# A two-layer transformer kernel: the second layer's sorted rows in two halves, scattered and loaded apart in the last round, and four result buffers

## Chip, core and metric

The kernel runs on one core of a Trainium2 chip. The metric is the device time of one execution in microseconds (us). Engines: TensorE (PE in the profile, its weight loads PEld), VectorE (DVE), ScalarE (ACT), GpSimd (POOL), and SyncE (SP), which issues DMAs.

## The reference, cut to what matters

The input has 4096 tokens of 128 numbers. Each of two layers adds, to the normed tokens' residual, an attention and a mixture of experts. The part that the change touches is the second layer's expert part and the sum that ends the program:

```python
def _L1_ffn_ref(hidden_states, ln_w, ln_b, router_w, gate_w, up_w, down_w, sh_gate, sh_up, sh_down):
    normed = _layernorm(hidden_states, ln_w, ln_b)
    xf = normed.reshape(-1, h)
    logits = xf @ router_w                       # 8 experts
    top_idx = jnp.argmax(logits, axis=-1)
    top_score = jax.nn.sigmoid(jnp.max(logits, axis=-1))
    def body(acc, ew):
        g, u, d, e = ew
        w = jnp.where(top_idx == e, top_score, 0.0)[:, None]
        xe = xf * w
        return (acc + jax.nn.silu(xe @ g) * (xe @ u) @ d, None)
    routed, _ = jax.lax.scan(body, jnp.zeros_like(xf), (gate_w, up_w, down_w, jnp.arange(E)))
    shared = jax.nn.silu(xf @ sh_gate) * (xf @ sh_up) @ sh_down
    return hidden_states + (routed + shared).reshape(b, s, h)
...
x = x + _L1_attn_ref(xn, ...) + _L1_ffn_ref(xn, ...)
```

Every token goes to one expert. Shared expert, attention (a Laplacian attention with an erf) and residual need all of the token's own row; the routed expert needs only the scaled input `xe`.

## The kernel before

Four stages follow one another. The first is layer 0's attention, in 8 rounds of 512 tokens (to about 1690 us). The second is layer 0's experts, over tiles of 128 sorted rows. The third ("rounds") is all of layer 1 but its routed experts, again in 8 rounds of 512 tokens; each engine runs a hand-written order, `LAYER1`, a table of steps with due times, repeated every `PERIOD1` = 27. The fourth (the "expert stage") is layer 1's routed experts: 40 tiles of 128 sorted rows in `SORT1` = 10 groups of 4 tiles.

Rounds and expert stage are tied by the DRAM tensor `xs1`. A round's rows are built in the tile `xes` (two buffers, 512 tokens each). A row has 260 numbers (`ROW1`): 128 of the scaled input (`xes[..., 0:P]`, written by ScalarE in the step `xes`), 4 that hold the token's number (by VectorE in the step `rank`, which also computes the row's place, `slots1`), and 128 of residual, attention and shared expert summed (by VectorE in the step `fin`, L1709, the round's last). POOL's four `scatter` steps (L695, one for 128 tokens each) write the rows to their places, sorted by expert, and wait for all three:

```python
pool.wait_ge(rows1_ready, r + 1); pool.wait_ge(xes_ready, r + 1); pool.wait_ge(fin_free, r + 1)
```

In the last round a chain of three small `table` steps on PE and VectorE computes which expert and which place in `xs1` each tile has (`expert1_i`, `place1_i`, `tail1_i`). SP writes a tile of zeros behind each expert's rows (L505, 8 DMAs), waits for all scatters and for the tables, and loads six groups (L563, four DMAs of 128 rows for a group) into the tile `zin1`, which has `NZIN1` = 6 buffers; each further group is loaded when the group six before it has been read for the last time. `zin1` lies on memory that the rounds use for `xn1`, `xn1T`, `xfT`, `ls1`, `ls2` and others.

The expert stage on PE, step `s` of 13: four transposes of group `s` (L1249), gate and up products of group `s-1` (L1260, 8 matmuls of 512 columns), transposes of `hm1` of group `s-2` (L1270), and the down product of group `s-3` (L1281). VectorE copies the token numbers (L1717) and the transposed input `xinT1` (L1718), multiplies gate and up (L1725), copies (L1732), and adds the residual half of the row to the product: `y1_tm` (L1738, two buffers, 4 tiles each). POOL writes the result of each tile to the output rows of its tokens with an indirect DMA (L702, four a group). At the end SP waits for the last of them and all engines meet at a barrier.

PE enters the expert stage when the last `fin` (`fin_free`), the tables and the first loaded group are there.

Of the kernel before, what the change touches and what calls it, by code (L numbers as in the profile page):

```python
# [18 lines left out]
P = 128  # L19
# [29 lines left out]

CAP = TOKENS + P  # L50
HEAD1 = P + 4
ROW1 = HEAD1 + P
NZIN1 = 6
TILES0 = TOKENS * TOPK // P + E0
# [110 lines left out]
def build(nc, io, out):  # L165
# [16 lines left out]
    with ctx:  # L182
# [63 lines left out]
        ids_first = sb("ids_first", [P, TT, HEAD1 - P], I32)  # L246
# [9 lines left out]
         place1_i, tail1_i, count1, slots1, choice1, slot1f, tokens1, yg, biasl, w_l1, rows1,  # L256
# [35 lines left out]
             ("slots1", [P, 2, TT], I32), ("choice1", [P, TT], F32), ("slot1f", [P, TT], F32), ("tokens1", [P, TILES1], I32),  # L292
# [5 lines left out]
             ("hm1", [P, 2, 4, 2 * P], F32), ("hmT1", [P, 2, 2 * T], F32), ("y1_tm", [P, 2, 4, P], F32)])  # L298
# [106 lines left out]
        y1_stored = [sem(f"y1_stored{i}") for i in range(2)]  # L405
# [36 lines left out]
        LAP_MU = 0.5 ** 0.5  # L442

# [27 lines left out]
        def _(sp):  # L471
# [103 lines left out]
            for i in range(2):  # L575
                sp.wait_ge(y1_stored[i], 64 * len(range(i, SORT1, 2)))

        @block.gpsimd
        def _(pool):
# [12 lines left out]
            pool.iota(ids_first[:, :, :], [[P, TT], [0, HEAD1 - P]], base=0, channel_multiplier=1)  # L592
# [86 lines left out]
            for what, r, n in order1["POOL"]:  # L679
                if what == "gather":  # L680
                    b, t, k = r % 2, n % TT, n // TT
                    c = t * TOPK + k
                    if n == 0:
                        pool.wait_ge(slots_ready, r + 1)
                        if r >= 2:
                            pool.wait_ge(yg_used, r - 1)
                    pool.indirect_dma_start(  # L687
                        yg[:, b, k, t, :], None, ys0, bass.IndirectOffsetOnAxis(slots0[:, r, c:c + 1], 0),
                        ).then_inc(gathered[b][k // 3], 16)
                elif what == "scatter":  # L690
                    if n == 0:
                        pool.wait_ge(rows1_ready, r + 1)
                        pool.wait_ge(xes_ready, r + 1)
                        pool.wait_ge(fin_free, r + 1)
                    pool.indirect_dma_start(  # L695
                        xs1, bass.IndirectOffsetOnAxis(slots1[:, r % 2, n:n + 1], 0), xes[:, r % 2, n, :], None,
                        ).then_inc(scattered1[r % 2], 16)

            for g in range(SORT1):
                pool.wait_ge(y1_ready, g + 1)  # L700
                for j in range(4):
                    pool.indirect_dma_start(  # L702
                        out.rearrange("b t c -> (b t) c"), bass.IndirectOffsetOnAxis(tokens1[:, 4 * g + j:4 * g + j + 1], 0),
                        y1_tm[:, g % 2, j, :], None, bounds_check=TOKENS - 1, oob_is_err=False).then_inc(y1_stored[g % 2], 16)
# [206 lines left out]
        def _(pe):  # L911
# [331 lines left out]
            for s in range(SORT1 + 3):  # L1243
# [44 lines left out]
        def _(dve):  # L1288
# [310 lines left out]
            for what, r, n in order1["DVE"]:  # L1599
# [55 lines left out]
                elif what == "rank":  # L1655
# [8 lines left out]
                    dve.tensor_scalar(xes[:, b, :, P:HEAD1].bitcast(I32), ids_first[:, :, :], float(T * r), None, ALU.add)  # L1664
# [42 lines left out]
                elif what == "fin":  # L1707
                    dve.wait_ge(side2_full, SIDE2["fin", r, 0] + 1)
                    dve.tensor_tensor(xes[:, b, :, HEAD1:ROW1], acc_all[:, r, :, :], tiles(pair[:, 1, :]), ALU.add)\  # L1709
                        .then_inc(fin_free, 1)  # L1710

            for s in range(SORT1 + 3):
# [84 lines left out]
```

## Time and profile before

| | us |
|---|---|
| median of 3 runs | 2165.09 (2164.91 to 2166.24) |
| profiled execution, its own time | 2164.85 |
| its span in the profile | 2163.1 |
| PE busy in the span | 1892.2 (87%) |
| VectorE, ScalarE, POOL busy | 1346.1, 1126.5, 939.9 |
| first transpose of the expert stage | at 2071.43 |
| last POOL output DMA issued | at 2152.62 |

The span is what the profile shows; the time of the execution has 1.75 us more around it. Starts are counted from the start of the span. "SPq" is the SP sequencer issuing DMAs; "PEclk" is the clock granted to TensorE as a share of full speed.

### The profile page before, as it was taken

Reading aid. Unit: us, or ns where it says so; the run is one execution under the profiler, and the core shown is the slowest. Engines: PE = TensorE matmul, PEld = TensorE weight load, DVE = VectorE, ACT = ScalarE, POOL = GpSimd, SP = SyncE. Lnnn points to the kernel's source line nnn. Section 1 sums busy time; section 2 is a strip of 40 time slices with the busy share of each in tenths; the row PEclk is TensorE's granted clock in tenths of the full one; section 3 lists DMA queues with packets and bytes.
Section 4 is the critical chain, followed back from the end, with each engine's and each line's share of the span. In section 5 each row is a group of like instructions: output and inputs, shape, how many; then the busy total and the mean of one; then the engine's idle time right before and its main releaser. Section 6 shows DMA issues by size and latency. Waiting matters only on the chain.

```text
span 2163.1 us, 29141 instructions
## 1 busy us (share of the span) xinstructions
PE 1892.2 (87%) x9518; PEld 1249.5 (58%) x9518; DVE 1346.1 (62%) x2812; ACT 1126.5 (52%) x1956; POOL 939.9 (43%) x1115
## 2 busy tenths in 40 slices
PE   5999899999989998999899989999998594777776
PEld 3665576556656665666476556656664593444444
DVE  5556755685667567656855685667645244888733
ACT  1455555554545555555555555545546242988721
POOL 4332535254424443353435254515532345777325
PEclk8999999999999999999999999999999797888878
DMA  1000000000000000000000000000004674112131
GB/s 48 1 1 6 1 7 12 8 2 8 12 6 3 10 8 6 3 13 10 1 5 13 8 1 8 13 1 3 8 11 117 186 213 112 52 58 58 51 104 45
DMA packets 81775, 66.70 MB, mean 31 GB/s; under 512 B 11262, under 2 KB 73487, under 8 KB 81626
## 3 DMA queue, kind: packets, MB, share of 16 engines
q1 hardware_dynamic: 63418, 38.13, 6.2%
q0 software_dynamic: 11008, 23.16, 3.5%
q10 hardware_dynamic: 7200, 3.54, 0.6%
q8 instruction: 79, 1.29, 0.3%
q14 instruction: 70, 0.57, 0.1%
HBM read 36.20 MB, written 29.12 MB: 30 GB/s over the span
## 4 chain that ended last, share of the span: by engine, by line
PE 61%; DVE 15%; POOL 11%; issue 7%; SPq 3%; ACT 2%; DMA 1%; POOLq 0%; ACTq 0%; DVEq 0%
PE ring L1008 10%; PE acc L1048 10%; PE ring L1031 8%; POOL yg L687 6%; PE ring L1035 5%; PE ring L1036 5%; PE ring L1037 5%; DVE negmax L1476 5%; PE ring L1011 3%; DVE rot_a L1467 2%; DVE rot_b L1468 2%; PE misc L946 2%; SPq L520 1%; POOL xs L695 1%; PE misc L953 1%
## 5 line engine op out<-in xcount | busy, mean ns | idle before, releaser
L1476 DVE TENSOR_REDUCE negmax<-ring 128x1 f32<-128x512 f32 x1024 | 694.6, 688 | 445.1 <-PE ring L1008 249.8
L749 ACT ACTIVATE probs<-ring 128x512 f32<-128x512 f32 x1024 | 603.8, 597 | 610.0 <-PE ring L1037 409.6
L1008 PE MATMUL ring<-kmask,qrep 96*128 96x512 f32 x1024 | 457.1, 446 | 74.2 <-DVE negmax L1476 72.4
L1031 PE MATMUL ring<-qrep,kmask 128*128 128x512 f32 x1024 | 416.4, 407 | 10.2 <-ACT probs L749 8.8
L1008 PEld LDWEIGHTS ring<-kmask,qrep 96*128 96x128 f32 x1024 | 194.7, 190 | 284.6 <-DVE negmax L1476 155.0
L590 POOL TENSOR_TENSOR pool_spare<-neghalf 128x1 f32<-128x1 f32 x64 | 12.3, 192 | 585.6 <-ACT krep L742 583.3
L636 POOL TENSOR_TENSOR rot_a<-rot_a,rot_b 128x512 f32<-128x512 f32 x128 | 163.5, 1278 | 214.1 <-DVE rot_b L1468 213.6
L1048 PE MATMUL acc<-probs,vext 128*9 128x512 f32 x2048 | 250.9, 608 | 0.0
L1031 PEld LDWEIGHTS ring<-qrep,kmask 128*128 128x128 f32 x1024 | 195.5, 191 | 65.3 <-ACT qrep L758 13.9
L641 POOL TENSOR_TENSOR u_lo<-rot_a,u_hi 128x512 fp32r<-128x512 f32 x128 | 165.5, 1293 | 98.4 <-ACT u_hi L754 98.4
L1011 PE MATMUL ring<-pos_hi,u_hi 128*128 128x512 f32 x512 | 205.4, 401 | 0.0
L1035 PE MATMUL ring<-u_hi,pos_hi 128*128 128x512 f32 x512 | 203.1, 397 | 0.0
L1036 PE MATMUL ring<-u_hi,pos_lo 128*128 128x512 f32 x512 | 202.7, 396 | 0.0
L1037 PE MATMUL ring<-u_lo,pos_hi 128*128 128x512 f32 x512 | 201.5, 394 | 0.0
L630 POOL TENSOR_SCALAR kmask<-krep,headmask 128x512 fp32r<-128x512 f32 x256 | 172.8, 689 | 0.0
L687 POOL DMA_INDIRECT yg<-ys,slots x128 | 137.8, 1077 | 47.8 <-issue 38.7
L659 POOL DMA_INDIRECT xs<-xk,slots x128 | 128.0, 1000 | 48.4 <-issue 30.5
L754 ACT ACTIVATE u_hi<-rot_a 128x512 fp32r<-128x512 f32 x128 | 80.6, 630 | 105.0 <-POOL rot_a L636 105.0
L1048 PEld LDWEIGHTS acc<-probs,vext 128*9 128x9 f32 x2048 | 44.0, 91 | 129.8 <-issue 113.3
L1037 PEld LDWEIGHTS ring<-u_lo,pos_hi 128*128 128x128 f32 x512 | 96.3, 188 | 23.6
L1036 PEld LDWEIGHTS ring<-u_hi,pos_lo 128*128 128x128 f32 x512 | 96.1, 188 | 22.4
L1035 PEld LDWEIGHTS ring<-u_hi,pos_hi 128*128 128x128 f32 x512 | 97.2, 190 | 20.6
(306 smaller groups left out, 2752.1 us busy)
## 6 DMA issues: line engine op xcount, KB each, us to landing
ys<-y_tm SPq DMA_DIRECT2D x40, 256.0 KB, 2.7
zin<-xs SPq DMA_DIRECT2D x120, 64.0 KB, 2.1
zin<-xs SPq DMA_DIRECT2D x40, 130.0 KB, 2.2
zin<-xs ACTq DMA_DIRECT2D x40, 64.0 KB, 2.4
xs<-zeros SPq DMA_DIRECT2D x33, 64.0 KB, 1.6
x_in<-in_x SPq DMA_DIRECT2D x8, 256.0 KB, 2.8
xs<-xk,slots POOLq DMA_INDIRECT x128, 2.3
yg<-ys,slots POOLq DMA_INDIRECT x128, 2.6
```

Of the source, the lines that this page charges most:

```text
L630: ins = pool.tensor_scalar(kmask[:, HG * (g % 3) + h, :], krep[:, :], headmask[:, h:h + 1], 1.0, ALU.mult, ALU.mult)
L641: pool.tensor_tensor(u_lo[:, u_of(g), n, :], rot_a[:, k % 2, :], u_hi[:, u_of(g), n, :].bitcast(F32), ALU.subtract).then_inc(ulo_ready, 1)
L687: pool.indirect_dma_start(yg[:, b, k, t, :], None, ys0, bass.IndirectOffsetOnAxis(slots0[:, r, c:c + 1], 0),).then_inc(gathered[b][k // 3] ...
L749: act.activation(probs[:, i % NPROB, :], ring2[:, i % 2, :], ACT.Exp, scale=float(HD) ** -0.5).then_inc(ring2_free, 1)
L1008: ins = pe.matmul(ring1[:, r % 2, :], qrep[0:96, g % 3, t * P:(t + 1) * P], kmask[0:96, HG * (g % 3) + h, :], start=True, stop=not rel(g))
L1011: ins = pe.matmul(ring1[:, r % 2, :], u_hi[:, u_of(g), h, t * P:(t + 1) * P], pos_hi[:, :], start=False, stop=True)
L1031: ins = pe.matmul(ring2[:, r % 2, :], kmask[:, HG * (g % 3) + h, at_keys], qrep[:, g % 3, :], start=True, stop=not rel(g))
L1035: pe.matmul(ring2[:, r % 2, :], pos_hi[:, at_keys], u_hi[:, u, h, :], start=False, stop=False)
L1036: pe.matmul(ring2[:, r % 2, :], pos_lo[:, at_keys], u_hi[:, u, h, :], start=False, stop=False)
L1037: ins = pe.matmul(ring2[:, r % 2, :], pos_hi[:, at_keys], u_lo[:, u, h, :], start=False, stop=True)
L1048: ins = pe.matmul(acc[32 * h:32 * h + HD + 1, :], vext[:, KIND[g], n, HG * HEADS_OF[g] + h, :], probs[:, (g * 16 + HG * n + h) % NPROB, :] ...
L1476: dve.tensor_reduce(negmax[:, g % 2, t, h:h + 1], ring1[:, r % 2, :], AX.X, ALU.max, negate=True).then_inc(ring1_free, 1)
```

## The change

A row of `xs1` stays 260 numbers long but now is two halves of 130 (`HALF1`): the scaled input with two numbers that hold the token's, and the residual sum with two more. `half_rows` is a view of `xs1` with two rows for each, and `halves1` holds the places in it (twice the slot, plus 0 or 1). In rounds 0 to 6 whole rows are scattered as before. In the last round POOL has four new steps, `heads` (`HEADS1`), which scatter the first halves and wait for the places and the scaled input alone, and its four `scatter` steps move the second halves alone. SP, which so far waited for all scatters, now waits for the readers of the memory under `zin1` (`resid_done`, `ups_free`, `lap_used`) and for the heads, loads the first halves of six groups, then waits for the rests and loads the second halves of the six groups (to `rest1_full`); groups 6 to 9 are loaded as whole rows. VectorE waits for `rest1_full` before the addition of the residual. That addition is now two instructions of two tiles each, each with its own increment of `y1_ready`, POOL waits for each of them ahead of two output DMAs, and `y1_tm` has four buffers (`NY1`).

```diff
-HEAD1 = P + 4
-ROW1 = HEAD1 + P
+HALF1 = P + 2
+ROW1 = 2 * HALF1
 NZIN1 = 6
+NY1 = 4
...
+HEADS1 = (26.7, 30.6, 33.1, 37)
...
         if r == rounds - 1:
+            if engine == "POOL":
+                for n, at in enumerate(HEADS1):
+                    got.append((PERIOD1 * r + at, ("heads", r, n)))
...
-            def load_rows1(s):
+            def load_rows1(s, lo, hi, full):
...
-                    sp.dma_start(zin1[:, s % NZIN1, j, :], xs1[bass.ds(places[j], P), :])\
-                        .then_inc(zin1_full[s % NZIN1], 16)
+                    sp.dma_start(zin1[:, s % NZIN1, j, lo:hi], xs1[bass.ds(places[j], P), lo:hi]).then_inc(full, 16)
...
             for b in range(2):
-                sp.wait_ge(scattered1[b], rounds // 2 * TT * 16)
+                sp.wait_ge(scattered1[b], len(range(b, rounds - 1, 2)) * TT * 16)
             sp.wait_ge(table_dve, 6)
+
+            sp.wait_ge(resid_done, rounds)
+            sp.wait_ge(ups_free, up_turn(rounds - 1, 5) + 1)
+            sp.wait_ge(lap_used, 3 * (rounds - 1) + 2)
+            sp.wait_ge(heads_scattered, TT * 16)
             for s in range(NZIN1):
-                load_rows1(s)
+                load_rows1(s, 0, HALF1, zin1_full[s])
+            sp.wait_ge(rests_scattered, TT * 16)
+            for s in range(NZIN1):
+                load_rows1(s, HALF1, ROW1, rest1_full[s])
             for s in range(SORT1 - NZIN1):
-                sp.wait_ge(y1_ready, s + 1)
-                load_rows1(s + NZIN1)
+                sp.wait_ge(y1_ready, 2 * (s + 1))
+                load_rows1(s + NZIN1, 0, ROW1, zin1_full[s])
...
+                    else:
+                        pool.indirect_dma_start(
+                            half_rows, bass.IndirectOffsetOnAxis(halves1[:, 1, n:n + 1], 0), xes[:, r % 2, n, HALF1:ROW1],
+                            None).then_inc(rests_scattered, 16)
+                elif what == "heads":
+                    if n == 0:
+                        pool.wait_ge(rows1_ready, r + 1)
+                        pool.wait_ge(xes_ready, r + 1)
                     pool.indirect_dma_start(
-                        xs1, bass.IndirectOffsetOnAxis(slots1[:, r % 2, n:n + 1], 0), xes[:, r % 2, n, :], None,
-                        ).then_inc(scattered1[r % 2], 16)
+                        half_rows, bass.IndirectOffsetOnAxis(halves1[:, 0, n:n + 1], 0), xes[:, r % 2, n, 0:HALF1], None,
+                        ).then_inc(heads_scattered, 16)
 
             for g in range(SORT1):
-                pool.wait_ge(y1_ready, g + 1)
                 for j in range(4):
+                    if j % 2 == 0:
+                        pool.wait_ge(y1_ready, 2 * g + j // 2 + 1)
...
                     if g:
-                        pe.wait_ge(y1_ready, g)
+                        pe.wait_ge(y1_ready, 2 * g)
...
+                    if r == rounds - 1:
+                        for h in range(2):
+                            dve.tensor_scalar(halves1[:, h, :], slot1f[:, :], 2.0, float(h), ALU.mult, ALU.add)
...
                 if g >= 0:
+                    if g >= NY1:
+                        dve.wait_ge(y1_stored[g % NY1], 64 * (g // NY1))
+                    if g < NZIN1:
+                        dve.wait_ge(rest1_full[g], 64)
                     dve.wait_ge(y1_full, g + 1)
-                    if g >= 2:
-                        dve.wait_ge(y1_stored[g % 2], 64 * (g // 2))
-                    dve.tensor_tensor(y1_tm[:, g % 2, :, :], tiles(ring1[:, 1, :]), zin1[:, g % NZIN1, :, HEAD1:ROW1], ALU.add)\
-                        .then_inc(y1_ready, 1)
+                    for h in range(2):
+                        dve.tensor_tensor(y1_tm[:, g % NY1, 2 * h:2 * h + 2, :], tiles(ring1[:, 1, :])[:, 2 * h:2 * h + 2, :],
+                                          zin1[:, g % NZIN1, 2 * h:2 * h + 2, HALF1:HALF1 + P], ALU.add).then_inc(y1_ready, 1)
```

POOL's order at the end of the rounds, before: the last rows are the scatters of rounds 6 and 7 (`xs` is `xs1` here, a row of 260 numbers) and the first output DMAs.

```order
L687 DMA yg<-ys,slots_72 128x128 x12
L695 DMA xs<-xes,slots_178 33920x260 [waits fin_free,xes_ready,rows1_ready]
L695 DMA xs<-xes,slots_178 33920x260 x3
L695 DMA xs<-xes,slots_178 33920x260 [waits fin_free,xes_ready,rows1_ready]
L695 DMA xs<-xes,slots_178 33920x260 x3
L702 DMA out<-y_tm,tokens_181 4096x128 [waits y1_ready]
L702 DMA out<-y_tm,tokens_181 4096x128 x3
```

The same place on POOL, after:

```order
L718 DMA xs<-xes,slots_178 33920x260 [waits fin_free,xes_ready,rows1_ready]
L718 DMA xs<-xes,slots_178 33920x260 x2
L729 DMA xs<-xes,halves_179 67840x130 [waits xes_ready,rows1_ready]
L718 DMA xs<-xes,slots_178 33920x260
L729 DMA xs<-xes,halves_179 67840x130 x3
L722 DMA xs<-xes,halves_179 67840x130 [waits fin_free,xes_ready,rows1_ready]
L722 DMA xs<-xes,halves_179 67840x130 x3
L737 DMA out<-y_tm,tokens_182 4096x128 [waits y1_ready]
L737 DMA out<-y_tm,tokens_182 4096x128
L737 DMA out<-y_tm,tokens_182 4096x128 [waits y1_ready]
```

Four half-row scatters stand ahead of the last wait for `fin_free`, one of them ahead of round 6's last scatter; only half rows are left behind that wait.

SP's queue between the zero tiles and the loads of the first group, before (one row for each kind, the first of its kind at that place):

```order
L505 DMA xs<-zeros 128x260
L559 TENSOR_LOAD place_i [waits scattered1_1,table_dve,scattered1_0,zeroed]
L563 ISA
L563 DMA zin_192<-xs 128x260
...
L559 TENSOR_LOAD place_i [waits y1_ready]
```

And after:

```order
L520 DMA xs<-zeros 128x260
L574 TENSOR_LOAD place_i [waits resid_done,ups_free,table_dve,lap_used,scattered1_1,heads_scattered,scattered1_0,zeroed]
L578 ISA
L578 DMA zin_193<-xs 128x130
...
L574 TENSOR_LOAD place_i [waits rests_scattered]
...
L574 TENSOR_LOAD place_i [waits y1_ready]
L578 ISA
L578 DMA zin_193<-xs 128x260
```

The wait for the last round's whole rows is gone from ahead of the loads; 24 loads of half rows (130 numbers) stand ahead of the wait for the rests, 24 more behind it, and the first wait for `y1_ready` comes after all 48.

## Rows read from the trace of the kernel before

**Rows 1.** Page, part 2: busy tenths and PE clock in 40 slices.
```profile
PE   5999899999989998999899989999998594777776
PEclk8999999999999999999999999999999797888878
```

**Rows 2.** Chain that ended last, stretch 2058 to 2075: start, us, what.
```profile
2058.07 1.13 PE pair L1237 x4
2059.22 0.70 DVE xes L1709
...
2060.72 0.96 POOL xs L695
...
2064.51 2.46 DMA xs<-xes,slots
...
2073.94 1.11 PE ring L1249 x4
```

**Rows 3.** Timeline, start of the expert stage: start, us, engine, line [idle before].
```profile
2067.57 14.58 SPq L563 DMA_DIRECT2D zin<-xs  x24
2071.43 1.08 PE L1249 MATMUL ring<-ident,zin 128*128 128x128 f32 x4 [12.25 <-DMA zin<-xs]
2072.55 0.17 DVE L1717 COPY tokens<-zin 128x4 int32<-128x4 int32 x1 [12.65 <-PE ring L1249]
2072.63 0.68 DVE L1718 COPY xinT<-ring 128x512 f32<-128x512 f32 x1
```

**Rows 4.** Timeline, the last round: places, scaled input, scatters, zero tiles, `ls2`'s last reader.
```profile
2035.54 1.13 ACT L857 ACTIVATE xes<-pair,sc 128x128 f32<-128x128 f32 x4
2036.13 0.16 DVE L1665 CAST slots<-slot1f 128x4 int32<-128x4 f32 x1
2038.30 0.96 POOL L695 DMA_INDIRECT xs<-xes,slots  x1 [0.30 <-issue]
2040.31 4.72 SPq L505 DMA_DIRECT2D xs<-zeros  x8
2046.85 1.49 DVE L1699 SCALAR_TENSOR_TENSOR la<-ls,la 128x1280 f32<-128x1280 f32 x1
```

**Rows 5.** Timeline, steady stage: the first result, and group 6's transposes.
```profile
2091.67 0.69 DVE L1738 TENSOR_TENSOR y_tm<-ring,zin 128x512 f32<-128x512 f32 x1 [0.74 <-PE ring L1281]
2104.54 0.60 PE L1249 MATMUL ring<-ident,zin 128*128 128x128 f32 x4
```

**Rows 6.** Timeline, the end: group 7's result, its first output DMA, the last one, the drain.
```profile
2136.97 0.69 DVE L1738 TENSOR_TENSOR y_tm<-ring,zin 128x512 f32<-128x512 f32 x1 [0.74 <-PE ring L1281]
2138.45 0.98 POOL L702 DMA_INDIRECT out<-y_tm,tokens  x1 [1.25 <-DVE y_tm L1738]
...
2152.62 0.98 POOL L702 DMA_INDIRECT out<-y_tm,tokens  x1 [0.30 <-issue]
...
L182 POOLq DRAIN x1: 15303/15303/15303, 2147.5 to 2147.5; - x1
```

**Rows 7.** DMA issues of 64 KB (layer 0), and DMA queue totals, 1688:1694 then 2068:2080.
```profile
1687.57 6.63 SPq L520 DMA_DIRECT2D zin<-xs  x12
zin<-xs SPq DMA_DIRECT2D x11, 64.0 KB, 2.0
q1 hardware_dynamic: 1365, 0.63, 37.3%
q1 hardware_dynamic: 2573, 2.39, 73.0%
```

**Rows 8.** Stretches: busy us (instructions) by engine, then PEclk, DMA share, GB/s.
```profile
2060.00:2064.00 4.00, 0.00 (x0) 0.00 (x0) 0.00 (x0) 0.00 (x0) 2.67 (x3) 0.50 0.18 67
2078.00:2079.00 1.00, 1.00 (x3) 0.42 (x2) 0.00 (x0) 0.50 (x1) 0.00 (x0) 0.65 0.57 154
```

**Rows 9.** Timeline: a POOL DMA beside VectorE's `la` step; an instruction of 256 columns.
```profile
1997.88 1.71 POOL L687 DMA_INDIRECT yg<-ys,slots  x1 [0.30 <-issue]
2033.86 0.62 DVE L1677 SCALAR_TENSOR_TENSOR lz<-ring,biasl 128x256 f32<-128x256 f32 x2 [0.23 <-PE ring L1176]
```

More of the change, by code:

```diff
@@ L245, in build @@
         spare = sb("spare", [P, 1])
-        ids_first = sb("ids_first", [P, TT, HEAD1 - P], I32)
+        ids_first = sb("ids_first", [P, TT, 2 * (HALF1 - P)], I32)
         pool_spare = sb("pool_spare", [P, 1])
@@ L404, in build @@
         zin1_full = [sem(f"zin1_full{i}") for i in range(NZIN1)]
-        y1_stored = [sem(f"y1_stored{i}") for i in range(2)]
+        rest1_full = [sem(f"rest1_full{i}") for i in range(NZIN1)]
+        heads_scattered = sem("heads_scattered")
+        rests_scattered = sem("rests_scattered")
+        y1_stored = [sem(f"y1_stored{i}") for i in range(NY1)]
         xinT1_full = sem("xinT1_full")
@@ L442, in build, with numbers @@
         LAP_MU = 0.5 ** 0.5
+        half_rows = xs1.rearrange("n (h c) -> (n h) c", h=2)
+        def numbers(ap):
+            return ap.rearrange("p t (h c) -> p t h c", h=2)
         def gate_turn(r, j):
@@ L562, in load_rows1 @@
                 for j in range(4):
-                    sp.dma_start(zin1[:, s % NZIN1, j, :], xs1[bass.ds(places[j], P), :])\
-                        .then_inc(zin1_full[s % NZIN1], 16)
+                    sp.dma_start(zin1[:, s % NZIN1, j, lo:hi], xs1[bass.ds(places[j], P), lo:hi]).then_inc(full, 16)
             zero_tails(E1, tail1_i, xs1, ROW1, 2 + E0 + E1, 2)
             for b in range(2):
-                sp.wait_ge(scattered1[b], rounds // 2 * TT * 16)
+                sp.wait_ge(scattered1[b], len(range(b, rounds - 1, 2)) * TT * 16)
             sp.wait_ge(table_dve, 6)
+            sp.wait_ge(resid_done, rounds)
+            sp.wait_ge(ups_free, up_turn(rounds - 1, 5) + 1)
+            sp.wait_ge(lap_used, 3 * (rounds - 1) + 2)
+            sp.wait_ge(heads_scattered, TT * 16)
             for s in range(NZIN1):
-                load_rows1(s)
+                load_rows1(s, 0, HALF1, zin1_full[s])
+            sp.wait_ge(rests_scattered, TT * 16)
+            for s in range(NZIN1):
+                load_rows1(s, HALF1, ROW1, rest1_full[s])
             for s in range(SORT1 - NZIN1):
-                sp.wait_ge(y1_ready, s + 1)
-                load_rows1(s + NZIN1)
-            for i in range(2):
-                sp.wait_ge(y1_stored[i], 64 * len(range(i, SORT1, 2)))
+                sp.wait_ge(y1_ready, 2 * (s + 1))
+                load_rows1(s + NZIN1, 0, ROW1, zin1_full[s])
+            for i in range(NY1):
+                sp.wait_ge(y1_stored[i], 64 * len(range(i, SORT1, NY1)))
         @block.gpsimd
@@ L694, in _ @@
                         pool.wait_ge(fin_free, r + 1)
+                    if r < rounds - 1:
+                        pool.indirect_dma_start(
+                            xs1, bass.IndirectOffsetOnAxis(slots1[:, r % 2, n:n + 1], 0), xes[:, r % 2, n, :], None,
+                            ).then_inc(scattered1[r % 2], 16)
+                    else:
+                        pool.indirect_dma_start(
+                            half_rows, bass.IndirectOffsetOnAxis(halves1[:, 1, n:n + 1], 0), xes[:, r % 2, n, HALF1:ROW1],
[4 more added lines that the diff above has]
+                        pool.wait_ge(xes_ready, r + 1)
                     pool.indirect_dma_start(
-                        xs1, bass.IndirectOffsetOnAxis(slots1[:, r % 2, n:n + 1], 0), xes[:, r % 2, n, :], None,
-                        ).then_inc(scattered1[r % 2], 16)
+                        half_rows, bass.IndirectOffsetOnAxis(halves1[:, 0, n:n + 1], 0), xes[:, r % 2, n, 0:HALF1], None,
+                        ).then_inc(heads_scattered, 16)
             for g in range(SORT1):
-                pool.wait_ge(y1_ready, g + 1)
                 for j in range(4):
+                    if j % 2 == 0:
+                        pool.wait_ge(y1_ready, 2 * g + j // 2 + 1)
                     pool.indirect_dma_start(
                         out.rearrange("b t c -> (b t) c"), bass.IndirectOffsetOnAxis(tokens1[:, 4 * g + j:4 * g + j + 1], 0),
-                        y1_tm[:, g % 2, j, :], None, bounds_check=TOKENS - 1, oob_is_err=False).then_inc(y1_stored[g % 2], 16)
+                        y1_tm[:, g % NY1, j, :], None, bounds_check=TOKENS - 1, oob_is_err=False)\
+                        .then_inc(y1_stored[g % NY1], 16)
         @block.scalar
@@ L1663, in _ @@
                         dve.wait_ge(scattered1[b], r // 2 * TT * 16)
-                    dve.tensor_scalar(xes[:, b, :, P:HEAD1].bitcast(I32), ids_first[:, :, :], float(T * r), None, ALU.add)
+                    dve.tensor_scalar(numbers(xes[:, b, :, :])[:, :, :, P:HALF1].bitcast(I32), numbers(ids_first[:, :, :]),
+                                      float(T * r), None, ALU.add)
+                    if r == rounds - 1:
+                        for h in range(2):
+                            dve.tensor_scalar(halves1[:, h, :], slot1f[:, :], 2.0, float(h), ALU.mult, ALU.add)
                     dve.tensor_copy(slots1[:, b, :], slot1f[:, :]).then_inc(rows1_ready, 1)
@@ L1708, in _ @@
                     dve.wait_ge(side2_full, SIDE2["fin", r, 0] + 1)
-                    dve.tensor_tensor(xes[:, b, :, HEAD1:ROW1], acc_all[:, r, :, :], tiles(pair[:, 1, :]), ALU.add)\
+                    dve.tensor_tensor(xes[:, b, :, HALF1:HALF1 + P], acc_all[:, r, :, :], tiles(pair[:, 1, :]), ALU.add)\
                         .then_inc(fin_free, 1)
```

8 lines of the change are left out of this document (4 added, 4 removed).

## Prediction

> **What bounds the kernel now.** The page first: TensorE is above 80% busy nearly everywhere until three quarters of the span, and the change leaves those stages alone; the last quarter, where PE falls to four tenths and then rises to seven, is where the change acts, and its clock falls there too [rows 1]. So the averages of the page say nothing, and I read the chain that ended last from 2058 on. It runs PE (transposes of the last round), VectorE (the last `fin`, L1709, ends at 2059.91), POOL (four scatters), a DMA that lands 2.46 us after the last scatter's start, at 2066.97, and then SP's loads before PE goes on at 2073.94 [rows 2]. In the timeline of that gap PE has been idle for 12.25 us when it transposes group 0 at 2071.43, and then waits once more for group 1's load; SP's first load starts at 2067.57, 0.6 us after the scatters landed [rows 3]. From 2074 on PE works without a gap in groups of 6.53 us. At the end the bound changes: from group 7's result (ready at 2137.66) POOL issues 12 output DMAs back to back, 2138.45 to 2153.60, 1.29 us apart, and its drain ends at 2162.8, 9.2 us after its last DMA [rows 6]. The end thus hangs on group 7's result, that on PE's steady groups, those on the moment at which PE could start on groups 0 and 1. What is early there is early at the end, one for one.
>
> **The heads.** The last round's first halves need the places (VectorE done at 2036.29) and the scaled input (ScalarE done at 2036.67). POOL is then at round 6's third scatter; the order puts a head ahead of its fourth, at 2038.30, where the fourth stood, and the other three behind it [rows 4]. Five instructions at the 1.26 us from one to the next that the scatters show (2064.51 less 2060.72, over 3) [rows 2] put the last head at 2043.3, landed 2.5 us later at 2045.8. Nobody waits for round 6's last scatter in that time. VectorE's two additional small instructions (0.16 us as its neighbour L1665 [rows 4]) move the places to 2036.6, still not after ScalarE.
>
> **SP's new waits.** Zero tiles: issued to 2045.03, landed some 2 us later (a landing of SP's loads takes 2.0 [rows 7]), at about 2047. `lap_used` is VectorE's L1699, ending at 2048.34 [rows 4]; the other readers of that memory come ahead of it in the round. So the wait for `lap_used` ends last, and SP's first load starts 0.6 us later, at 2048.95. Queued behind the waits are loads only. 24 loads took 14.58 us, 0.61 each [rows 3]; 24 half loads at that pace end at 2063.6. The first group is complete after four loads and a landing of 2.0 us: 2053.4; each later one 2.5 us after, the sixth by 2066.
>
> **Half-row loads.** No load of 520-byte rows is in the trace. Bounds: layer 0's loads of 64 KB (512-byte rows) are issued 0.55 us apart (6.63 over 12) and land in 2.0 us [rows 7]; the 130 KB loads are 0.61 apart. A packet takes 16 engines x 6 us x 0.373 / 1365 = 26 ns there and 16 x 12 x 0.730 / 2573 = 54 ns here, so a half load should occupy the queues half as long as a whole one. I take 0.61 for its pace, the higher. The transfers are thus not made cheaper, and twice as many are issued, but beside ScalarE's and VectorE's work of the last round, where SP was idle.
>
> The Trainium skill, "DMA: Bandwidth & Descriptors", section "Bandwidth", speaks against it: batch transfers to 1 MiB or more, those under 64 KB are descriptor-dominated, and the page's anatomy of a DMA puts a fixed cost of some 2.0 us on each. If those 2.0 us were paid one after the other, the 24 additional loads would cost 48 us; by the rows just cited they overlap in the queue, 0.55 to 0.61 us apart, and the additional loads cost 14.6 us of SP alone.
>
> **PE's start.** PE's wait for `fin_free` ends with L1709 at 2059.91, 6.5 us after group 0's heads have landed. Group 0's transposes start at about 2060.0 instead of 2071.43. Group 1's follow when VectorE has copied `xinT1`: in the trace that copy ends 1.88 us after group 0's transposes start (2073.31 less 2071.43) [rows 3], so they start at 2061.9 against 2073.94 [rows 2]. Gain: **12.04 us**. The wait for group 1's load, 0.6 us, is gone too and is in this number.
>
> **The rests.** POOL scatters them where it did the whole rows (2060.7 to 2065.5, landed at 2067.0), and SP's second 24 loads begin at 2067.6, where the whole-row loads began [rows 3]. Group 0's rest is there by 2071.4. VectorE needs it for its first addition, at 2091.67 [rows 5] less 12.0, that is 2079.6: 8 us of margin, which grows by 4 us a group (a group loads in 2.5 and computes in 6.5). These loads end at about 2082.3. Behind them in SP's queue are group 6's whole-row loads, which used to wait for `y1_ready` (now true at 2080.3, 12.0 before the end of that addition): issued from 2082.3, landed by 2086.8. Group 6's transposes want them at 2104.54 [rows 5] less 12.0 = 2092.5. Margin 5.7 us. The cover holds, at nothing.
>
> **The halved additions.** An instruction of 256 columns takes 0.31 us where two stand in a row (0.62 for two) [rows 9], against 0.69 for the 512 columns of L1738. POOL's first output DMA of a group may start some **0.32 us** earlier; it starts 0.79 us after its release, POOL is free by then, and 12 more follow at 1.29 us. I take 0.32; ends: 0 and 0.38. The second half costs VectorE about 0.06 us a group, hidden, as it waits 0.74 us for PE ahead of each L1738 [rows 5, 6].
>
> **Four result buffers.** Group 9's addition waits for an output DMA now, but POOL, at work on group 7's and 8's, reaches it only at 2148.75: 0.
>
> **Sum.** 12.04 + 0.32 = 12.36 us off the profiled execution's 2164.85: 2152.5. Its time is 0.24 us under the median of the runs, so 2152.7; I say 2152.6. Bounds of what no row settles: the halving 0 to 0.38, PE's clock (next part) from 1 us of gain on to 6 of loss.
>
> **Rivals.** (1) *The clock.* The granted clock is 0.50 (1.2 of the two levels, 1.2 and 2.4 GHz) from 2060 and 1.00 only after 2078.7; 4.7 us after the gapless work began [rows 8, 2]. My sum takes these 4.7 us over. If they run from group 0's transposes, 1.9 us of slow clock go, worth 1.0 (half of the work done in them): 2151.6. If the clock rises no earlier than it did, at 2078.7, PE is slow for 16.8 us instead of 4.7, and loses half of the 12.1: 2158.6. For it speaks that PE idles before as after; against it, that the rise came after work in a row, which now begins earlier. Chance of losing over 3 us: 0.07.
>
> (2) *SP's queue becomes the bound*, and the kernel slower. 52 loads (24 + 24 + 4) now stand between SP's release and group 6, where 28 stood. At a pace p they are landed at 2048.95 + 52p + 2.0 and wanted at 2092.5: from p = 0.80 us they are late, from 1.04 the 12.36 us are used up. At twice the present pace (1.22, as if a half load cost two issues) they are 21.9 us late: 2174.4. Against it: 0.55 and 0.61 in [rows 3, 7]. For it: no load of this form is in the trace. Slower by over 0.2%: 0.04; a part of the gain lost: 0.03.
>
> (3) *The change doesn't do what it says*: PE's start does not move, because another wait stands there (a head that lands late: it would have to be 6.5 us late before it counts, and 20 to undo all), or the end does not follow (the drain, 15.3 us in its row [rows 6], most of it beside the last DMAs). Then about 2164.7: 0.04. A POOL DMA did take 1.71 us beside VectorE's `la` step instead of 0.96 [rows 9, 4]; four heads so stretched end 3 us later, at 2046.3, landed at 2048.8, and cost 0.4 us at most at a place with 6.5 to spare.
>
> The Trainium skill, "SBUF — State Buffer", section "SBUF: two separate sides", would have POOL's descriptors blocked for as long as VectorE holds their shared port; by that rule the trace agrees at the 1.71, and it changes only this last sum.
>
> **How the numbers follow.** The forecast, 2150.5 to 2155.5: by the bounds without a late clock (2151.6 to 2153.0), with the 1.3 us between the three runs on either side and a us for terms each rounded: 0.82. Late clock 0.07, part lost in SP's queue 0.03 (both 2155.5 to 2160.8), no change 0.04, slower 0.04. For 8 in 10 and the half of the late clock the range is 2150.0 to 2157.5. A difference of 0.2%, 4.3 us, is what can be told from no change: faster 0.91, same 0.05, slower 0.04.
>
> **What would show it.** In the changed profile: four half scatters on POOL between 2038 and 2045; SP's loads from about 2049; PE's first L1285 within 0.2 us of the last `fin`'s end; no wait of VectorE for the rest loads and none of PE for group 6; the first output DMA about 12.3 us earlier; 1.29 us between the last twelve. The prediction is wrong if a rest or group 6 is waited for, if the clock stays at 0.50 well past 2067, or if the time from POOL's last DMA to the end is not 9.2 us.

## The result, and the profile after

| | before | after |
|---|---|---|
| first set of runs, median | 2165.0 us (4 runs, 2162.63 to 2166.24) | 2147.77 us (4 runs, 2146.81 to 2150.52) |
| profiled execution, its own time | 2164.85 | 2147.14 |
| its span | 2163.1 | 2145.3 |

The ratio of after to before is 0.9924 (95% interval 0.9907 to 0.9941). The forecast was 2152.6 us, 2150.0 to 2157.5: right in direction, too small in size, and the measured 2147.77 lies 2.2 us under the lower end. Two more sets, taken with the experiments, gave 0.9935 (0.9916 to 0.9954) and 0.9926 (0.9911 to 0.9942). Over all sets the median is 2147.6 us for 16 executions of the changed kernel and 2163.2 for 68 of the kernel before, whose standard deviation is 3.0 us.

The chain that ended last, of the changed kernel, where [rows 2] stood for before (start, us, what):

```profile
2054.52 1.11 PE pair L1273 x4
2055.64 0.83 issue
2056.46 1.10 PE ring L1285 x4
2057.59 0.17 DVE tokens L1757
2057.76 0.60 DVE xinT L1758
2058.36 0.14 issue
2058.49 1.09 PE ring L1285 x4
2059.58 3.41 PE ring L1296 x4
2062.99 2.46 PE pair L1296 x4
```

POOL's scatters, their landing and SP's loads are gone from it; PE's transposes of group 0 follow the last `fin`, and those of group 1 follow VectorE's copy.

The timeline of the changed kernel's last round, where [rows 4] stood, with the scatters of the halves (L729 heads, L722 rests) and SP's loads:

```profile
2032.72 0.16 DVE L1705 CAST slots<-slot1f 128x4 int32<-128x4 f32 x1
2034.75 0.96 POOL L729 DMA_INDIRECT xs<-xes,halves  x1 [0.30 <-issue]
2036.01 0.96 POOL L718 DMA_INDIRECT xs<-xes,slots  x1 [0.30 <-issue]
...
2039.81 0.96 POOL L729 DMA_INDIRECT xs<-xes,halves  x1 [0.30 <-issue]
...
2043.31 1.49 DVE L1739 SCALAR_TENSOR_TENSOR la<-ls,la 128x1280 f32<-128x1280 f32 x1
2045.44 41.06 SPq L578 DMA_DIRECT2D zin<-xs  x56
2055.67 0.69 DVE L1749 TENSOR_TENSOR xes<-acc_all,pair 128x512 f32<-128x512 f32 x1 [7.14 <-PE pair L1273]
2056.46 1.09 PE L1285 MATMUL ring<-ident,zin 128*128 128x128 f32 x4 [0.83 <-issue]
2057.17 0.96 POOL L722 DMA_INDIRECT xs<-xes,halves  x1 [16.40 <-DVE xes L1749]
```

The last head's row in the list of DMA issues, with its us from issue to landing:

```profile
xs<-xes,halves POOLq DMA_INDIRECT x1, 3.6
```

It starts at 2039.81 and so lands at 2043.4. `lap_used`'s instruction (L1739) ends at 2044.80, 1.4 us behind that, and SP's first load starts 0.64 us later. The last `fin` (L1749) ends at 2056.36, and PE's first transpose starts 0.10 us after it, where [rows 2] and [rows 3] had 11.52. The round stands some 3.5 us earlier than in the trace of before; no instruction of the change is ahead of it (see the controls).

SP's loads in the changed kernel, 2045 to 2060.2, then the DMA issues of 2045.5 to 2058 and the queue total (where [rows 7] stood):

```profile
2045.44 13.87 SPq L578 DMA_DIRECT2D zin<-xs  x24
```

```profile
q1 hardware_dynamic: 2880, 1.33, 44.3%
...
zin<-xs SPq DMA_DIRECT2D x22, 65.0 KB, 1.8
```

0.58 us a load, landed in 1.8 us. A packet of 520 bytes takes 16 x 12.5 x 0.443 / 2880 = 31 ns.

PE's clock in the changed kernel, where [rows 8] stood (a stretch's busy us by engine, then PEclk, DMA share, GB/s):

```profile
2040.00:2044.00 4.00, 3.38 (x4) 1.17 (x4) 3.35 (x4) 3.97 (x4) 0.77 (x1) 0.57 0.55 176
2063.00:2064.00 1.00, 1.00 (x2) 0.46 (x2) 0.34 (x1) 0.60 (x1) 0.00 (x0) 0.50 0.02 4
2064.00:2065.00 1.00, 1.00 (x3) 0.33 (x2) 0.35 (x1) 0.00 (x0) 0.00 (x0) 0.82 0.00 0
```

It rises in the slice from 2064.0 on (0.82 there: at about 2064.4), 5.9 us after group 1's transposes began at 2058.49; before it was 4.8 us.

The end of the changed kernel, where [rows 6] stood: group 7's result, its first output DMA, the last one, and the drains of POOL and SP:

```profile
2122.13 0.76 DVE L1781 TENSOR_TENSOR y_tm<-ring,zin 128x256 f32<-128x256 f32 x2 [0.81 <-PE ring L1317]
2123.35 0.98 POOL L737 DMA_INDIRECT out<-y_tm,tokens  x1 [1.24 <-DVE y_tm L1781]
...
2137.52 0.98 POOL L737 DMA_INDIRECT out<-y_tm,tokens  x1 [0.30 <-issue]
...
L188 POOLq DRAIN x1: 13113/13113/13113, 2132.0 to 2132.0; - x1
L188 SPq DRAIN x1: 7/7/7, 2139.9 to 2139.9; - x1
```

The last output DMA ends at 2138.50 and the span at 2145.3: 6.8 us, where before had 9.5 (2153.60 to 2163.1). That is the surprise. It isn't the landing of the last output: SP waits for that and is through at 2139.9 (2155.0 before), and only POOL's drain goes on. So the 17.8 us between the two spans are 3.55 ahead of the last `fin`'s end (2059.91 less 2056.36), 11.55 between it and the last output DMA's end (93.69 less 82.14), and 2.70 behind that.

### The profile page after: what moved, and what is told of

Same layout as the page of the kernel before. It is cut to its first block, busy times and chain, and to the rows that moved or that the text cites. A ratio compares the mean times of both kernels' runs of the same rounds, so it can differ in the third digit from the quotient of the medians.

```text
span 2145.3 us, 29241 instructions
## 1 busy us (share of the span) xinstructions
PE 1895.4 (88%) x9518; PEld 1250.3 (58%) x9518; DVE 1345.4 (63%) x2824; ACT 1126.8 (53%) x1956; POOL 945.4 (44%) x1119
## 3 DMA queue, kind: packets, MB, share of 16 engines
q8 instruction: 79, 1.29, 0.2%
## 4 chain that ended last, share of the span: by engine, by line
PE 63%; DVE 15%; POOL 10%; issue 6%; SPq 2%; ACT 2%; DMA 1%; POOLq 0%; DVEq 0%; ACTq 0%
PE ring L1044 10%; PE acc L1084 10%; PE ring L1067 8%; POOL yg L709 6%; PE ring L1071 5%; PE ring L1072 5%; PE ring L1073 5%; DVE negmax L1512 5%; PE ring L1047 3%; DVE rot_a L1503 2%; DVE rot_b L1504 2%; PE misc L982 2%; PE misc L989 1%; SPq L535 1%; POOL xs L718 1%
```

## Experiments

### Controls: both kernels again

No edit. They tell which of the three parts vary by themselves.

> The kernel before, once more, as a control for what moves without any edit. The two traces at hand differ by 17.8 us of span: 3.6 us are gained before the last fin ends (2059.91 against 2056.36), 11.6 between that and POOL's last output DMA (2153.60 less 2059.91 against 2138.50 less 2056.36), 2.6 in the drain behind it (9.5 against 6.8 us). Theory A: only the 11.6 us belong to the change, the other 6.2 us vary from execution to execution. Then this run's trace shows a last fin somewhere between 2056 and 2061, a tail behind the last output DMA anywhere from 6.5 to 9.5 us, and the ratio is 1.000 with the spread of single times 3 us or more. Theory B: both differences belong to the change's code. Then this run shows the last fin at 2059.9 and the tail at 9.5, each within 0.5 us, and 93.7 us between them.

> The changed kernel, once more. Theory A (the 6.2 us outside the stage vary by themselves): last fin between 2056 and 2061, tail 6.5 to 9.5 us, the stretch between last fin and last output DMA's end 82.1 us within 0.5; over many executions the gain against before is 12 to 15 us, under the 17.2 of the first medians. Theory B (they belong to the code): last fin at 2056.4 and tail at 6.8 again, gain 17 us.

> The changed kernel a third time, on the same chip as the next run. By the theory as it now stands (11.5 us in the stage, 2.65 in the tail, the rest of the first medians' 17.2 chance of the executions): stretch from last fin to last output DMA 82.1 us, tail 6.8, ratio 0.9935 (14 us) within its interval. By the theory that the first medians were right: 0.992.

Measured: c1_before 2162.98 us against 2163.15 beside it, ratio 0.9996 (0.9983 to 1.001); c2_after 2148.41, ratio 0.9935 (0.9916 to 0.9954); c3_after 2146.95 against 2164.56, ratio 0.9926 (0.9911 to 0.9942), an interval that holds both of the ratios that its expectation named.

The three stretches of each trace, read like those above (end of the last `fin`; from it to the end of the last output DMA; from there to the end of the span), with all experiments, in us:

| run | last fin | fin to group 1's transposes | fin to last output DMA | tail | POOL's indirect DMAs |
|---|---|---|---|---|---|
| before | 2059.91 | 14.03 | 93.69 | 9.50 | 328 |
| c1_before | 2058.01 | 13.89 | 93.56 | 9.43 | 328 |
| e2_results_only | 2055.61 | 13.68 | 92.61 | 9.48 | 328 |
| t5_loads_halved | 2061.59 | 13.82 | 92.86 | 9.45 | 328 |
| p1_one_more_pool | 2058.37 | 14.06 | 93.27 | 9.56 | 329 |
| p2_two_more_pool | 2056.40 | 13.99 | 93.38 | 6.72 | 330 |
| t1_four_more_pool | 2058.41 | 14.18 | 93.09 | 6.80 | 332 |
| e3_loads_held | 2056.75 | 13.38 | 92.28 | 6.87 | 332 |
| after | 2056.36 | 2.13 | 82.14 | 6.80 | 332 |
| c2_after | 2055.75 | 2.13 | 82.14 | 6.81 | 332 |
| c3_after | 2055.21 | 2.13 | 81.60 | 6.89 | 332 |
| e1_heads_only | 2058.98 | 2.13 | 82.45 | 6.87 | 332 |
| t4_warm | 2056.41 | 1.75 | 79.17 | 6.82 | 332 |
| t6_warm_again | 2054.80 | 1.74 | 80.69 | 6.81 | 332 |
| p8_eight_more_pool | 2061.16 | 13.74 | 93.25 | 7.19 | 336 |
| p16_sixteen_more_pool | 2054.67 | 18.03 | 96.70 | 7.83 | 344 |

The last `fin` moves between 2054.7 and 2061.6 among kernels that are alike ahead of the last round and differ little in it (t4 and t6 shorten it by a product, see below). One kernel alone moves it by 1.9 us (before and c1_before), so most of this is chance, as theory A of the control had it. Three traces of the changed kernel lie at the early end of it, 2055.2 to 2056.4, and e1_heads_only, the same up to there, at 2059.0. The tail, in contrast, does not vary: 9.4 to 9.6 or 6.7 to 7.8, by kernel. There theory A was wrong and theory B right: the 2.65 us belong to the change.

The stretch between them varies a little with the granted clock. It rose from 0.50 to 1.00 between 2.7 and 4.8 us after group 1's transposes began in the traces without early loads (4.8 in before and c1_before, 3.7 in e2, 3.6 in e3, 3.5 in t5), and 5.9, 5.9, 4.8 and 6.0 us after it in after, c2_after, c3_after and e1. A us of it costs PE half a us: c3_after, where it rose at about 2062.1, has the stretch 0.54 us shorter than after and c2_after.

```profile
2062.00:2063.00 1.00, 1.00 (x3) 0.38 (x2) 0.50 (x1) 0.47 (x1) 0.00 (x0) 0.94 0.00 0
```

### Only the heads; only the results

e1_heads_only, the changed kernel with the results as before:

```diff
-NY1 = 4
+NY1 = 2
...
-                    for h in range(2):
-                        dve.tensor_tensor(y1_tm[:, g % NY1, 2 * h:2 * h + 2, :], ...).then_inc(y1_ready, 1)
+                    dve.tensor_tensor(y1_tm[:, g % NY1, :, :], tiles(ring1[:, 1, :]), zin1[:, g % NZIN1, :, HALF1:HALF1 + P], ALU.add)\
+                        .then_inc(y1_ready, 1)
...
-                    if j % 2 == 0:
-                        pool.wait_ge(y1_ready, 2 * g + j // 2 + 1)
+                    if j == 0:
+                        pool.wait_ge(y1_ready, g + 1)
```

e2_results_only is the kernel before with the opposite edits (`NY1` = 4, two additions, two waits of POOL a group).

> The change without its part on the results: rows in halves, heads and rests scattered and loaded apart, but the addition is one instruction of four tiles, two result buffers, POOL waits once a group. By the sum: POOL's first output DMA of a group starts 0.3 us later than in the changed kernel, so last fin to last output DMA's end is 82.4 instead of 82.1 us, and the time is the changed kernel's plus 0.3. If the shorter tail behind the last DMA (6.8 for 9.5 us) comes from four buffers or from the halved waits, it is 9.5 here and the time is 3 us above the changed kernel's; if it varies by itself, it is anything from 6.5 to 9.5.

> The kernel before with the change's part on the results alone: additions in two halves, four buffers, two waits of POOL a group; whole rows scattered and loaded as before. By the sum: 0.3 us off, which no measurement here can tell from nothing; last fin to last output DMA's end 93.4 for 93.7 us. If the tail belongs to this part, it is 6.8 us here and the time is 3 us less than before's.

Measured: e1_heads_only 2149.5 us, ratio 0.993 (0.991 to 0.9949); e2_results_only 2164.54, ratio 1.0008 (0.9995 to 1.0021). In e1 the stage takes 82.45 us; the changed kernel's three traces have 81.60 to 82.14, so the stage alone doesn't tell the halving from the clock. The step itself does: from the start of group 7's addition to its first output DMA e1 takes 1.49 us, as before did (1.48), and the changed kernel 1.22.

```profile
2124.80 0.69 DVE L1780 TENSOR_TENSOR y_tm<-ring,zin 128x512 f32<-128x512 f32 x1 [0.81 <-PE ring L1317]
2126.29 0.98 POOL L737 DMA_INDIRECT out<-y_tm,tokens  x1 [1.25 <-DVE y_tm L1780]
```

In e2 the stage, 92.61, is 1.1 us shorter than before's: 0.35 of it ahead of group 1's transposes (a load's landing), 0.5 from the clock, which rose 1.1 us sooner behind them, the rest, 0.2, the halving. So the results' part is worth 0.26 us, too little for the times to show. The tail is 6.87 in e1 and 9.48 in e2: it comes with the heads' part.

### Loads held until the rests are scattered

```diff
             sp.wait_ge(heads_scattered, TT * 16)
+            sp.wait_ge(rests_scattered, TT * 16)
             for s in range(NZIN1):
                 load_rows1(s, 0, HALF1, zin1_full[s])
-            sp.wait_ge(rests_scattered, TT * 16)
```

> The changed kernel, but SP waits for the rests too before it loads any head: halves are scattered apart and loaded apart, and only the early loads are gone. My theory: the gain in the stage is the early loads alone, so PE's first transposes come 11 to 12 us after the last fin again, last fin to last output DMA's end is 93 to 94 us, and about 11.5 of the 14 us are given back (2160). If part of the gain came from smaller transfers or from the scatters, more of it stays. By theory P the tail stays 6.8 us, by the theory that the early start of the stage shortens it, it is 9.5.

Measured: 2158.32 us, ratio 0.9987 (0.9972 to 1.0001). Its timeline at PE's start, groups 0 and 1:

```profile
2067.74 1.09 PE L1285 MATMUL ring<-ident,zin 128*128 128x128 f32 x4 [11.72 <-DMA zin<-xs]
2070.13 1.12 PE L1285 MATMUL ring<-ident,zin 128*128 128x128 f32 x4 [1.29 <-DMA zin<-xs]
```

PE waits for the loads as in [rows 3], 10.99 us from the last `fin`. Of the changed kernel's 11.5 us in the stage 10.1 are given back (92.28 for 82.14), the tail stays. The expectation had 11.5 given back and 93 to 94 us; the 1.4 us between 93.69 and 92.28 are 0.65 of a shorter way to group 1, 0.26 of the halved additions, and some 0.5 of a clock that rose 3.6 us after group 1's start instead of 4.8. The early loads are the gain; scattering and loading in halves without them gives at most the 0.65.

### SP's queue with half loads

t5_loads_halved: the kernel before, whole-row scatters, but SP loads six groups in two halves of 130 numbers, the heads of all six first, and VectorE waits for the second halves:

```diff
             for s in range(NZIN1):
-                load_rows1(s)
+                load_rows1(s, 0, HEAD1 - 2)
+            for s in range(NZIN1):
+                load_rows1(s, HEAD1 - 2, ROW1)
```

> The kernel before (whole-row scatters, everything waited for as before), but SP loads the first six groups in two halves each: 48 loads of 520-byte rows where 24 of 1040 stood. Theory S: tail behind the last output DMA 6.8 us. Theory P: 9.5. For SP's queue: at 0.61 us a load the 48 take 29 us from the first on, the first groups' heads are there a little earlier than whole rows (they move half the bytes), group 6 is loaded in time, and last fin to last output DMA's end is 93 to 94 us; at twice the pace (1.2 us a load) group 6 and the rests are late, and it is over 110.

Measured, in one execution: 2165.71 us; stage 92.86 us, tail 9.45. The issues of its stage, KB each and us to landing:

```profile
zin<-xs SPq DMA_DIRECT2D x48, 65.0 KB, 1.9
zin<-xs SPq DMA_DIRECT2D x16, 130.0 KB, 2.4
```

48 loads in place of 24 cost nothing: nobody waits for them. The forecast's rival (2), SP's queue as the bound, is out, by this run and by the 0.58 us of the changed kernel.

### What the tail goes by

t1_four_more_pool: the kernel before with four indirect DMAs more on POOL (zeros, to a tensor `xs2` that nobody reads), at the heads' places:

```diff
+                elif what == "heads":
+                    if n == 0:
+                        pool.wait_ge(rows1_ready, r + 1)
+                        pool.wait_ge(xes_ready, r + 1)
+                    pool.indirect_dma_start(
+                        xs2, bass.IndirectOffsetOnAxis(slots1[:, r % 2, n:n + 1], 0), zeros[:, :], None,
+                        ).then_inc(spare_scattered, 16)
```

> The kernel before with four more indirect DMAs on POOL, at the places of the four heads in the last round, that write a tile of zeros to a DRAM tensor which nothing reads. It tells what shortened the tail between POOL's last output DMA and the end: 9.4 to 9.5 us in all three traces with whole-row scatters in the last round, 6.8 to 6.9 in all three with heads. Theory P: it goes by what POOL issued (332 indirect DMAs instead of 328). Then the tail is 6.8 to 6.9 us here. Theory S: it goes by SP's 24 additional loads or by the early start of the stage. Then it is 9.4 to 9.5. Last fin to last output DMA's end 93.6 us by both.

Measured, one execution: 2160.14 us. Its span and POOL's last row:

```profile
core 0 of [0], span 2158.3 us
...
2150.52 0.98 POOL L716 DMA_INDIRECT out<-y_tm,tokens  x1 [0.30 <-issue]
```

6.8 us from 2151.50 to 2158.3, with whole rows, whole loads and a late start of the stage: theory P. The tail goes by what POOL has issued. (Each indirect DMA here moves 128 rows; no run tells their number from that of the rows.) By which rule, four more kernels with 1, 2, 8 and 16 additional DMAs were to tell (`HEADS1` with as many entries, and from 8 on a tensor for every four):

> The kernel before with one more indirect DMA on POOL in the last round (zeros to a tensor that nothing reads): 329 in all. With 328 the time from POOL's last output DMA's end to the end of the span is 9.4 to 9.5 us, with 332 it is 6.8 to 6.9. If each indirect DMA takes the same off, it is 8.8 here. If it goes by blocks of four or by evenness it is 9.5 or something else.

> As before, two more: 330 indirect DMAs on POOL. By equal steps the tail is 8.1 us; by blocks 9.5 or 6.8.

> As before, eight more (they write to two tensors): 336 indirect DMAs. If equal steps go on, the tail is 4.1 us; if 332 had reached a floor, 6.8; if what is left in some ring of fixed size is worked off at the end, it may be anything up to a jump back to over 9.5.

> As before, sixteen more (to four tensors): 344 indirect DMAs, of which POOL is done by 2060, before the last fin. By a floor 6.8 us; by a ring with a period of up to 16, 9.5 again; by equal steps without a floor it would be below zero, so it must have turned by then.

p1_one_more_pool, span and last row of POOL:

```profile
core 0 of [0], span 2161.2 us
...
2150.66 0.98 POOL L716 DMA_INDIRECT out<-y_tm,tokens  x1 [0.30 <-issue]
```

9.56 us with 329 DMAs, but 6.72 with 330, 7.19 with 336 and 7.83 with 344. Equal steps (8.8 and 8.1 expected with 329 and 330) are out, and so is a floor at 6.8 or a return to 9.5 by 344: the tail falls by 2.8 us between 329 and 330 and then grows by 0.08 us a DMA (7.83 less 6.72, over 14). That is the form of a saw tooth; whether it comes again, and what it counts, was not tried, and each of the four numbers is one trace. (In p16 the sixteen DMAs also keep POOL busy beyond the last `fin`: group 1's transposes start at 18.03 us, 4.0 later than in before; the expectation had POOL done ahead of it.) The times, one each, are 2162.98, 2158.25, 2163.38 and 2161.02: too scattered for 2.8 us.

### The slow clock at the start of the stage

t4_warm and t6_warm_again are one kernel: the changed one with products on PE that nobody reads, one behind each table step, five ahead of the attention's last product, one behind it:

```diff
+            def warm(count):
+                pe.wait_ge(gates_free, 3 * rounds)
+                for i in range(count):
+                    pe.matmul(ring2[:, 0, :], gate_up[:, E1, 0:P], gate_up[:, E1, :], start=True, stop=True)
```

> The changed kernel with additional work on PE in the last round's idle time, whose results nobody reads: one product of 512 columns after each of the three table steps, five ahead of the attention's last product (L1266) and one behind it. It tests what the slow clock costs at the start of the expert stage. In the changed kernel the clock is 0.50 from 2041 to 2064, the attention product takes 4.61 us instead of 2.40, the transposes 1.11 for 0.60, and the first expert products 3.4 instead of 1.7 a pair of banks. If the additional work keeps the clock at 1.00: the last fin comes 2.7 us earlier, the stretch from it to the last output DMA is 79 instead of 82.1, together 5 to 6 us off (2143). If the clock falls all the same: the five products take 8.5 us at half speed and push the attention product back by some 4 us (2152). By theory P the tail is 6.8 in both.

> The changed kernel with the additional work that keeps PE's clock at 1.00, again. Its trace showed 5.3 us less than the changed kernel's between the last gather and the last output DMA (2.3 ahead of the last fin, 3.0 behind it), its times only some 2 us less, within the intervals. If the traces are right, its median is 5 us under that of the run beside it (ratio to the kernel before 0.991); if the additional work costs elsewhere what it saves in the stage, the two medians agree within 2 us.

Measured: t4_warm 2146.64 us, ratio 0.9927 (0.9908 to 0.9945); t6_warm_again 2144.19, ratio 0.9913 (0.9895 to 0.9931), beside c3_after's 0.9926. t4_warm's timeline on PE: the attention's last product, the work behind it, the first transposes and products of the stage:

```profile
2051.40 2.40 PE L1274 MATMUL acc<-la,v 128*128 128x128 f32 x8 [1.52 <-DVE la L1756]
2053.63 1.02 PE L1180 MATMUL ring<-gate_up 128*128 128x512 f32 x2
2055.03 0.66 PE L1283 MATMUL pair<-ident,o 128*128 128x128 f32 x4 [0.38 <-ACT o L926]
2056.51 0.63 PE L1295 MATMUL ring<-ident,zin 128*128 128x128 f32 x4 [0.83 <-issue]
2058.16 0.63 PE L1295 MATMUL ring<-ident,zin 128*128 128x128 f32 x4 [1.02 <-DVE xinT L1768]
2058.84 1.98 PE L1306 MATMUL ring<-gate_up,xinT 128*128 x4
```

and t6_warm_again's, the same products, with its clock by stretches:

```profile
2057.06 3.67 PE L1306 MATMUL ring<-gate_up,xinT 128*128 x4
```

```profile
2056.00:2060.00 4.00, 3.46 (x8) 1.82 (x9) 1.16 (x3) 0.00 (x0) 3.08 (x4) 0.65 0.65 150
2060.00:2062.00 2.00, 2.00 (x5) 0.77 (x5) 0.61 (x1) 0.60 (x1) 0.34 (x1) 0.85 0.64 168
```

The same product in the changed kernel, without that work, and t4_warm's clock behind the last `fin`:

```profile
2048.68 4.61 PE L1266 MATMUL acc<-la,v 128*128 128x128 f32 x8 [4.48 <-DVE la L1746]
```

```profile
2056.00:2060.00 4.00, 2.41 (x11) 1.52 (x12) 2.01 (x5) 0.28 (x1) 2.17 (x3) 1.00 0.51 114
```

The work kept the clock at 1.00 through the attention product (2.40 us for 4.61). In t4_warm it stayed there, and the stage took 79.17 us; in t6_warm_again it fell to half for some 3 us just as the expert products began (0.65 in a stretch of 4), and the stage took 80.69. The traces show 1 to 3 us behind the last `fin` (3 expected), and some 2.2 ahead of it (the product; 2.7 expected). The expectation's "0.50 from 2041 to 2064" is not quite so: in the changed kernel's trace the clock was 1.00 from 2044 to 2046, with PE nearly idle, and 0.50 again from about 2047.3, ahead of the product. The times show less: 2143 was expected of t4_warm, and t6_warm_again lies 2.8 us under c3_after beside it, where 5 or under 2 were expected. Over 12 executions of it the median is 2144.6 us, 3.0 under the changed kernel's 16, with intervals that overlap. It is the fastest kernel tried; that it beats the changed one is likely and not settled.

## Why the prediction was wrong

**Right, with its sizes.** What bounds the kernel, and that an early start shows at the end one for one: yes (e3_loads_held gives back 10.1 us). Heads between 2038 and 2045: the last started at 2039.81 in a trace that stands 3.55 us early, that is at 2043.4 (2043.3 in the forecast). It took 3.6 us to land where I had taken 2.5, so that it was there 1.4 us ahead of `lap_used`'s end and not 2.5: no cost, but a smaller margin than the sum had. The wait that ends last for SP is `lap_used`, and its first load 0.64 us later, as forecast. Half loads at 0.58 us and 1.8 to landing, taken at 0.61 and 2.0. The fixed cost of a DMA, which stood beside that sum, was not paid one after the other: 24 more of them overlap. (The Trainium skill, "DMA: Bandwidth & Descriptors", section "Anatomy of one DMA — SWDGE (gpsimd) path", gives those 2.0 us for DMAs that GpSimd issues; the loads here are SP's.) PE's start 0.10 us after the last `fin`. Gain up to group 1's transposes: 11.90 us (14.03 less 2.13), forecast 12.04. The rests: VectorE's additions wait for PE alone, 0.81 us each (0.74 before); PE never waits for group 6. The halving: 0.26 (1.48 less 1.22), forecast 0.32.

**Mis-sized, in this trace: the clock.** The sum took over 4.7 us of slow clock behind group 1's start; it was 5.9. PE's slower level for 1.1 us more (5.87 less 4.76) costs 0.55 us, the direction of rival (1) at a tenth of its price. Of the 12.36 us forecast the stage therefore gave 11.55 (11.90 + 0.26 - 0.55, summed 11.6). In c3_after it was 4.8 us and the stage gave 12.09; why the clock rises sooner in one execution than in another no run shows.

**Wrong: the tail.** "... its drain ends at 2162.8, 9.2 us after its last DMA" went into the sum as a constant, and the prediction was to be wrong "if the time from POOL's last DMA to the end is not 9.2 us". It was 6.6 by that measure (2132.0 and 13.1 of drain, less 2138.50), and the runs t1, p1 and p2 show that it went by the number of POOL's indirect DMAs: four more of them, with nothing else of the change, took 2.7 us off. Why, no run shows; that the number fell on the good side of the step was luck. I had counted the four heads as 1.26 us of POOL's time each with nobody waiting, and not that POOL's drain, the last thing in the program, would answer to their number. Rival (3) looked at the drain's 15.3 us, and only as something that might hold the end back.

**Wrong: the base and the range.** Stage and tail make 14.2 us. I took them off one execution's 2164.85 us and its neighbours' median, with the 1.3 us between three runs as their spread. Over 68 executions the kernel before stands at 2163.2 with a standard deviation of 3.0. Base and spread were both too good: 2163.2 less 12.36 is 2150.8, and 2163.2 less 14.2 is 2149.0. In all: the forecast's 2152.6, less 1.8 for the base, plus 0.8 for the stage, less 2.65 for the tail, less 1.4 that stay open, are 2147.6. The tail is the largest of these, and the one that a term of the sum had wrong.

**Open.** Between 14.2 us by the traces and 15.6 by all medians (2163.2 less 2147.6) stand 1.4 us. They would fit the chance of the executions ahead of the last `fin`, where single traces differ by up to 7 us; no run attributes them.

## What to carry to other kernels

When a gather or scatter stands between two stages, ask which part of a row the next stage wants first: here the half that was ready 23 us earlier sufficed to start, and the 12 us of scatter and load fell behind other work. Count what a change does to the very last instruction too (POOL's drain), read a gain of a few tenths from the step that it changes and not from a stage in which the clock moves by half a us, and take base and spread of a time from many executions, not from three.

## What the runs showed of the hardware that was not expected

- The time from POOL's last indirect DMA to the end of the program depends on how many it issued in all: 9.43 to 9.56 us with 328 or 329, 6.72 with 330, 6.80 to 6.89 with 332 (eight traces), 7.19 with 336, 7.83 with 344. All of these had the same 40 output DMAs at the end, the last of them 1.29 us apart.
- Loads of 128 rows of 520 bytes are issued 0.58 us apart by SP and land in 1.8 us; loads of 1040-byte rows 0.61 and 2.2 (2.4 to 2.5 where half loads stood ahead of them, in t5 and e3). A packet of 520 bytes took 31 ns, one of 1040 bytes 54.
- The granted clock rose from 0.50 to 1.00 between 4.8 and 5.9 us after group 1's start in three executions of the changed kernel. Nine products nobody reads kept it at 1.00 in one trace through the whole start of the stage; in the other it fell to 0.50 for some 3 us, although PE's two waits just ahead were the same in both (0.83 and 1.02 us).
- Executions of one kernel differed by up to 13.5 us (2157.84 to 2171.35 in 23), about as much as the change is worth; the last `fin` alone moved by 7 us between traces.
